# Late multi-query jobs apply values and output projection to 512 queries at once

## What was changed

From job 10 on, aO and aOP take all 512 queries: aO becomes one step per job with 12 matmuls of 512 columns (24 of 256 before), aOP one step with 3 matmuls of 512 columns (6 of 256 before), and the copy and the subtraction that make OH and OL are one each, of 512 columns. A job now fills a whole weight buffer, and the second such buffer (WH2, WL2) lies at the addresses of hh, OTH and hl, OTL of the local attention; the first job to fill it waits until the last reader of these is done. The order strings of PE, ACT, DVE and POOL and the bank string are new from about job 8 on.

```diff
+WIDE = 10
...
-    "O": ("aO", [(2 * b + 1,) for b in range(B)] + [(k,) for k in range(2 * B, 2 * NJ)]),
-    "P": ("aOP", [(k,) for k in range(2 * B, 2 * NJ)]), "Z": ("aOT", [(b,) for b in range(B)]),
+    "O": ("aO", [(2 * b + 1,) for b in range(B)] + [(k,) for k in range(2 * B, 2 * NJ) if k % 2 or k < 2 * WIDE]),
+    "P": ("aOP", [(k,) for k in range(2 * B, 2 * NJ) if k % 2 or k < 2 * WIDE]), "Z": ("aOT", [(b,) for b in range(B)]),
...
-        "SOQRSRPRSOSOPRSPRSRSORSPRSROROPRPOPF"),
...
+        "RPRSFSORSRQPSDSURSDRSOQRSPRSRSDSQRSORSRSPRSQSRORSRSPRSQSRORSRSPRSSRSRORSRSPRORRRPOPF"),
...
-        hh, hl = sb("hh", [P, 2, N], F32R), sb("hl", [P, 2, N], F32R)
+        with nc.sbuf_tensor("WH2", [P, NI, N], F32R) as WH2, nc.sbuf_tensor("WL2", [P, NI, N], F32R) as WL2:
+            pass
+        hh, OTH = sb("hh", [P, 2, N], F32R), sb("OTH", [P, 2, N], F32R)
+        hl, OTL = sb("hl", [P, 2, N], F32R), sb("OTL", [P, 2, N], F32R)
...
+        def wide(w, w2, j):
+            if (j - WIDE) % 2 == 0:
+                return w2
+            return w[:].rearrange("p a k h -> p (a k h)").rearrange("p (k q) -> p k q", k=NI)
...
-                        if half >= 2:
+                        if T // NI == WIDE:
+                            act.wait_ge(bank_filled, ring.filled(("wWO", U - 1), *[(k, U - 1, n) for k, m in (("wQK", NI), ("wVP", 2))
+                                                                                  for n in range(m)]))
+                        elif T // NI > WIDE:
+                            act.wait_ge(bank_filled, ring.filled(("aO", 2 * (T // NI - 2) + 1)))
+                        elif half >= 2:
...
-                        nc.scalar.copy(OH[:, hf % 2, :], ps[:, 0:H]).then_inc(act_used, 1)
+                        if hf // 2 >= WIDE:
+                            nc.scalar.copy(OH[:].rearrange("p a h -> p (a h)"), ps).then_inc(act_used, 1)
+                        else:
+                            nc.scalar.copy(OH[:, hf % 2, :], ps[:, 0:H]).then_inc(act_used, 1)
...
+                        elif hf // 2 >= WIDE:
+                            wh, wl = wide(WH, WH2, hf // 2), wide(WL, WL2, hf // 2)
+                            for k in range(NI):
+                                last = split_matmul(nc, ps, (VH[:, k, :], VL[:, k, :]), (wh[:, k, :], wl[:, k, :]),
+                                                    start=k == 0, stop=k == NI - 1)
...
-                        split_matmul(nc, y_ps[:, (hf % 2) * H:(hf % 2 + 1) * H], (w_h[:, o], w_l[:, o]),
-                                     (OH[:, hf % 2, :], OL[:, hf % 2, :]), start=first, stop=y_last[b] == item)\
+                        out, oh, ol = y_ps[:, (hf % 2) * H:(hf % 2 + 1) * H], OH[:, hf % 2, :], OL[:, hf % 2, :]
+                        if hf // 2 >= WIDE:
+                            out, oh, ol = y_ps[:], OH[:].rearrange("p a h -> p (a h)"), OL[:].rearrange("p a h -> p (a h)")
+                        split_matmul(nc, out, (w_h[:, o], w_l[:, o]), (oh, ol), start=first, stop=y_last[b] == item)\
```

More of the change, by code:

```diff
@@ L98 @@
         "gwdNdtdqrtrVQKQqrvStSfqSRSRQStqORSRSvPSOQRGPURSsRtSORDRsSPrtOtRrsPROStQrsSPSrpRsRpORSwPvlvrRsOSrQsPG"
[L99 to L102, removed]
-        "SOQRSRPRSOSOPRSPRSRSORSPRSROROPRPOPF"),
+        "RUbSGSUSDOrXSRQPSrDRgRgSgRONRddwdPvRvOSfPSOQRSPRSKSwSRQSRSRORSRPlROSGQPURSbSGSURSXQRSRORVRSPRSFSOQRS"
+        "PRSRDSDSRQRgRgRgSOSdSdSdQPSRORSNfPRSRSRQRSORSRSPRSGQURSRORSRDPSORSRQPSKSGRUSGRSOQRSPRSRSUSXQRSRORVRS"
+        "PRSFSOQRSPRSRDSDSRQRSRORSRSPSOQRSPRSRSGSUQRSRORSRSPRSNQRSRORSRDPSORSRQPSKSGRUSGRSOQRSPRSRSUSGQRSRORV"
+        "RPRSFSORSRQPSDSURSDRSOQRSPRSRSDSQRSORSRSPRSQSRORSRSPRSQSRORSRSPRSSRSRORSRSPRORRRPOPF"),
     "ACT": (
@@ L109 @@
         "RRQEtEqEORRvEEOQERGRERteOEReRErOtRrteROeEQrtErERpRpeOReEvvrROrEQGRebeEGOErEQRErRERgggEORNRvRvOEEOQRR"
[L110 to L113, removed]
+        "EKEEREQREREORREROGQERbEGEREQERREORVRYEREEOQRREREEREQRRRgggEOEEQEROERNERRERQEREORREREGEQRREORREEORREQ"
+        "KEGREGEREOQRREREEQERREORVRYREEEOQRREREEREQRREORREEEOQRREREGEQERREORRERENQERREORREEORREQKEGREGEREOQRR"
+        "EREEGQERREORVRYREEORREQEEREREOQRREREEQEROERREREQEROERREREQEROERREREEREROERREREORRROY"),
     "DVE": (
@@ L118 @@
         "qisvqsisdddiwimJqvqskqfissXqTisviiNwdddLqQVKQqSvSIfIqRSRSIQSIqORISRSvISIOQIRGUSRsISRsiOIRSiRIORssiRS"
[L119 to L124, removed]
+        "OiISQSIIRsRsiOSRwiIvmvRkSOIQssGRUSiSSiIGUIOSXITQISRNRSIRdIdOLwRdvRvROSfISIOQSRSRIKSIwSIRISQSIRRIORSR"
+        "mIRkOSGQUSIRSSIGIUSRQSIRIXRITORSVRSFSIRINIOQSRSRIRSISIRIQRRRSSdOSIdSQSIdIRIOSRILfSIRSRIRQSIRIOSRSIRS"
+        "IRGIUSQRIROSRRISIOSRRISQKSIGRSUSIRIGIOQSRSRSIRSIUQSIRIXRITORVSRSFSIRINIOQSRSRIRSISIRISQRIROSRSIRSIIO"
+        "QSRSRSIRSIGIUSQRIRIOSRSIRSIRLQSIRRIOSRRISIOSRRISQKSIGRSUSIRIGIOQSRSRSIRSIUIGSQRIRIORVRSFSIRIOSRRISQS"
+        "IUSIRISRIOQSRSRSIRSIIQSRIOSRSIRSIRIQSIROSRSIRSIRIQSIROSRSIRSIRSIISRIROSRSIRIRIORRROF"),
     "POOL": (
@@ L128 @@
         "aqdiqiJqinqamaJaiaqibqqinJqaiadadadmqiqiqibnTqaiaiaiaddqdqIIqIInIqIaIaIUIaiaIiIiiIIIiiImIUibIiUIITII"
-        "dIddIIIIIIImIUIbIIIIUITIIUIIIIIIIIIIIIdddIIIIIIIIUIIIIIIIIUIIIITIIIIUIIIIIIIIIIIIIIIIIUIIIIIUIIIIUII"
-        "IIIIIIIIIIIIIIIIIIIIIIIIII"),
+        "dIddIIIIIIIImIUIbIIUIIITIIIIIIIdIdIdIIIIIIIIIIUIIIIIUIIIIIUIIITIIIIIIIIIIIIIIUIIIIIIIIIIUIIIIIUIIIII"
+        "IIUIIIIIIIIIIIIIIIIIIIIIII"),
     "SP": (
@@ L141 @@
     "5324360235406342560354236054265364025360452630452635416230156325104326540125640523641502461340263450"
[L142 to L145, removed]
+    "2163451206352410365452430512460351246035124063512406352104653210645321065324106523014652301465230162"
+    "4530261452301645302164350216435021634052163405216340251630245163024516024351602415360241536024135602"
+    "4135602413560241536024153062415306241530624513064521306452130642513064152306415230641523064152306415"
+    "2306142530614235601423560143256014")
 class Plan:
@@ L347, in build @@
         wT = sb("wT", [P, 4, 4 * P])
-        OTH, OTL = sb("OTH", [P, 2, N], F32R), sb("OTL", [P, 2, N], F32R)
         wnegmax, wrowsum, winv = sb("wnegmax", [P, 8, 4]), sb("wrowsum", [P, 8, 4]), sb("winv", [P, 8, 4])
@@ L720, in _ @@
                             act.wait_ge(consts_set, 6)
-                        nc.scalar.copy(WH[:, half % 2, 0:n, q:q + P], ps[:, 0:n * P].rearrange("p (k q) -> p k q", q=P))\
-                            .then_inc(act_used, 1)
+                        if T // NI >= WIDE:
+                            dst = wide(WH, WH2, T // NI)[:, :, i * P:(i + 1) * P]
+                        else:
+                            dst = WH[:, half % 2, 0:n, q:q + P]
+                        nc.scalar.copy(dst, ps[:, 0:n * P].rearrange("p (k q) -> p k q", q=P)).then_inc(act_used, 1)
                     elif kind == "aO" and first_pass(item):
@@ L740, in _ @@
                         b = item[1]
-                        act.wait_ge(y_done, (2 * NQ + FC) * (b + 1))
+                        act.wait_ge(y_done, n_y[y_last[b]])
                         act.wait_ge(bank_filled, ring.filled(tok_before[("aYT", b)]))
@@ L922, in _ @@
                         dve.wait_ge(act_used, ring.act[item])
[L923 to L926, removed]
+                        high, low = WH[:, half % 2, 0:n, q:q + P], WL[:, half % 2, 0:n, q:q + P]
+                        if T // NI >= WIDE:
+                            high, low = (wide(w, w2, T // NI)[:, :, i * P:(i + 1) * P] for w, w2 in ((WH, WH2), (WL, WL2)))
+                        nc.vector.tensor_tensor(low, ps[:, 0:n * P].rearrange("p (k q) -> p k q", q=P), f32(high),
+                                                ALU.subtract).then_inc(dve_used, 1)
                     elif kind == "aO" and not first_pass(item):
@@ L929, in _ @@
                         dve.wait_ge(act_used, ring.act[item])
-                        nc.vector.tensor_tensor(OL[:, hf % 2, :], ps[:, 0:H], f32(OH[:, hf % 2, :]), ALU.subtract)\
-                            .then_inc(dve_used, 1)
+                        if hf // 2 >= WIDE:
+                            flat = lambda o: o[:].rearrange("p a h -> p (a h)")
+                            nc.vector.tensor_tensor(flat(OL), ps, f32(flat(OH)), ALU.subtract).then_inc(dve_used, 1)
+                        else:
+                            nc.vector.tensor_tensor(OL[:, hf % 2, :], ps[:, 0:H], f32(OH[:, hf % 2, :]), ALU.subtract)\
+                                .then_inc(dve_used, 1)
                     elif kind == "aG":
```

## The computation

```python
xn = _layernorm(x, axis=-1)
x = x + _L1_attn_ref(xn, ...) + _L1_ffn_ref(xn, ...)
...
def _L1_attn_ref(x, proj_q, proj_k, proj_v, proj_o):
    Q = jnp.einsum('bnd,hdk->bhnk', x, proj_q)
    K = jnp.einsum('bmd,dk->bmk', x, proj_k)
    V = jnp.einsum('bmd,dv->bmv', x, proj_v)
    logits = jnp.einsum('bhnk,bmk->bhnm', Q, K)
    weights = jax.nn.softmax(logits, axis=-1)
    O = jnp.einsum('bhnm,bmv->bhnv', weights, V)
    Y = jnp.einsum('bhnv,hdv->bnd', O, proj_o)
    return Y
```

## Where the time went without the edit

| | before |
|---|---|
| time, median of 3 runs | 731.69 us (731.2 to 732.35) |
| time of the profiled execution | 732.45 us |
| its span | 730.4 us |
| PE busy | 680.6 us (93%) |
| DVE busy | 592.1 us (81%) |
| ACT busy | 541.2 us (74%) |
| POOL busy | 500.3 us (69%) |
| matmuls (and weight loads) | 5848 (5848) |
| chain that ended last, by engine | PE 70%, DVE 12%, POOL 8%, ACT 6%, issue 4% |

### One profiled run, no edit

One profiled execution on the slowest core, in us unless ns is written; L12 is line 12 of the kernel. 1 busy time (PEld: TensorE's weight loads), 2 busy tenths in 40 slices (PEclk: granted clock), 3 DMA queues, 4 the chain that ended last, 5 costly groups with the idle time before them and its releaser, 6 DMA issues.

```text
span 730.4 us, 16442 instructions
## 1 busy us (share of the span) xinstructions
PE 680.6 (93%) x5848; PEld 569.7 (78%) x5848; DVE 592.1 (81%) x1323; ACT 541.2 (74%) x1508; POOL 500.3 (69%) x618
## 2 busy tenths in 40 slices
PE   5677999999899999989899999999999999999996
PEld 3456877767676777767688888898888998898995
DVE  5987878878787888879987797998788887887774
ACT  5557879888878898787778785676776667666663
POOL 5897978999889999999876464365354544544342
PEclk9688999999999999999999999999999999999999
DMA  6300000001110000210000000000000000000000
GB/s 213 109 23 1 3 23 23 24 1 45 27 29 2 24 22 24 70 40 24 23 1 2 23 1 1 2 1 15 1 1 2 15 1 1 1 1 16 1 1 15
DMA packets 14992, 15.65 MB, mean 21 GB/s; under 512 B 1728, under 2 KB 12736, under 8 KB 14912
## 3 DMA queue, kind: packets, MB, share of 16 engines
q1 hardware_dynamic: 14912, 14.61, 7.2%
HBM read 7.26 MB, written 1.05 MB: 11 GB/s over the span
## 4 chain that ended last, share of the span: by engine, by line
PE 70%; DVE 12%; POOL 8%; ACT 6%; issue 4%; DMA 0%; DVEq 0%; POOLq 0%; ACTq 0%
PE bank L221 15%; PE bank L223 14%; PE bank L222 14%; PE bank L1129 8%; PE bank L1268 3%; PE bank L1242 3%; PE bank L1251 2%; PE bank L1220 2%; ACT weights L705 2%; POOL rot L557 2%; DVE rot_b L987 2%; PE y_ps L221 2%; DVE sumsq L969 1%; PE y_ps L223 1%; PE y_ps L222 1%
## 5 line engine op out<-in xcount | busy, mean ns | idle before, releaser
L595 POOL TENSOR_TENSOR weights<-weights,inv 128x512 f32<-128x512 f32 (+3 forms) x144 | 143.4, 1006 | 124.2 <-DVE inv L916 124.0
L698 ACT ACTIVATE weights<-bank,negmax 128x512 f32<-128x512 f32 (+3 forms) x144 | 98.1, 682 | 38.8 <-issue 13.3
L721 ACT CAST WH<-bank 128x512 fp32r<-128x512 f32 (+3 forms) x144 | 82.1, 574 | 40.6 <-PE bank L1129 40.1
L923 DVE TENSOR_TENSOR WL<-bank,WH 128x512 fp32r<-128x512 f32 (+3 forms) x144 | 94.7, 660 | 17.8 <-PE bank L223 9.4
L909 DVE TENSOR_REDUCE negmax<-bank 128x1 f32<-128x512 f32 (+3 forms) x144 | 95.1, 660 | 6.5 <-PE bank L223 3.5
L705 ACT ACTIVATE weights<-bank,wnegmax 128x128 f32<-128x128 f32 x256 | 91.9, 389 | 6.2 <-DVE wnegmax L994 2.9
L557 POOL TENSOR_TENSOR rot<-rot,rot_b 128x512 f32<-128x512 f32 x64 | 82.1, 1282 | 14.8 <-DVE rot_b L987 14.5
L1129 PE MATMUL bank<-ident,weights 128*128 128x128 f32 x552 | 84.6, 274 | 1.9 <-ACT weights L698 1.3
L221 PE MATMUL bank<-WH,VH 128*128 128x256 f32 x280 | 81.8, 292 | 0.7 <-DVE WL L923 0.7
L222 PE MATMUL bank<-WL,VH 128*128 128x256 f32 x280 | 79.6, 284 | 0.0
L223 PE MATMUL bank<-WH,VL 128*128 128x256 f32 x280 | 79.5, 284 | 0.0
(11 more groups left out here) (185 smaller groups left out, 2031.8 us busy)
## 6 DMA issues: line engine op xcount, KB each, us to landing
V<-V SPq DMA_DIRECT2D x32, 192.0 KB, 2.9
V<-l_w_all_in SPq DMA_DIRECT2D x6, 259.5 KB, 2.9
gl<-l_w_all_in SPq DMA_DIRECT2D x6, 259.5 KB, 3.2
x_tok<-l_x_in SPq DMA_DIRECT2D x4, 256.0 KB, 5.4
out_dram<-x_tok SPq DMA_DIRECT2D x4, 256.0 KB, 2.3
KT<-l_rotary_in SPq DMA_DIRECT2D x1, 512.0 KB, 4.2
tables<-l_w_all_in SPq DMA_DIRECT2D x1, 512.0 KB, 3.6
tables<-l_w_all_in SPq DMA_DIRECT2D x1, 448.0 KB, 3.3
```

The lines of the kernel that those rows point to most:

```text
L595: nc.gpsimd.tensor_tensor(w, w, inv[:, T % 8:T % 8 + 1].to_broadcast([P, n]), ALU.mult)\
L698: nc.scalar.activation(weights[:, k, 0:n], ps[:, 0:n], ACT.Exp, bias=negmax[:, T % 8:T % 8 + 1], accum_out=rowsum[:, T % 8:T % 8 + 1]).the ...
L721: nc.scalar.copy(WH[:, half % 2, 0:n, q:q + P], ps[:, 0:n * P].rearrange("p (k q) -> p k q", q=P))\
L923: nc.vector.tensor_tensor(WL[:, half % 2, 0:n, q:q + P], ps[:, 0:n * P].rearrange("p (k q) -> p k q", q=P), f32(WH[:, half % 2, 0:n, q:q + ...
```

## On the chip

Change in run time: -0.27%.

| | before | after |
|---|---|---|
| time, median of 19 runs each, taken together | 732.93 us | 730.79 us |
| ratio, 95% interval | | 0.9973, 0.9965 to 0.9982 |
| time of the profiled execution | 732.45 us | 730.79 us |
| its span | 730.4 us | 728.7 us |

The kernel became 0.27% faster, about 2.0 us. Half of the matmuls for the values and the projection of the changed jobs are gone: 390 of the program's 5848. The page of the kernel after shows how little that is in busy time: 680.6 us of TensorE before, 675.8 us now. (A busy matmul in these records overlaps the next, so even the 4.8 us are not the gain.)

The account below looks back on a forecast made before the run. The prediction took TensorE to set the pace. 2.7 us saved by wider matmuls, less 0.7 us lost at the end, made about 2 us faster: 729.7 us, range 727.3 to 732.6 us.

Parts of the forecast that it names:

- TensorE pays by columns, so that halving the matmuls saves little: Values and projection matmuls: columns stay; two narrow ones cost 0.240 us against 0.230 us for one wide, about 0.01 us saved.
- the saving is 2.7 us, within 2.5 to 4 us: TensorE's values and projection: about 0.01 us for each of 15 pairs per job, over 26 jobs; 2.7 us taken.
- the shorter copies pay little, as ScalarE and VectorE have slack: OH and OL copies: a few tenths of a microsecond per job saved on VectorE and ScalarE, but the freed time pays little.
- the end gives back 0.7 us: Kernel's end: the whole last job does not pipeline as halves did; a charge of 0.7 us against the gain.
- 2.1 us were forecast: Behind the last transposes: wide aO about 1.3 us more, longer OH and OL, projection about 0.3 us; 2.1 us more together.
- these last transposes came earlier: Kernel's end: some 1.8 us of first-half aO and projection no longer precede the last transposes, if the softmax keeps up.
- coarser steps could open new waits in the full stretch, 735 us: Rival: TensorE waits about 0.15 us for each of 26 jobs, last transposes not earlier; about 735 us; slower had chance 0.18.

## Review

### Why the prediction was right, and where its terms were off

**The main cause.** The kernel became 2.0 us faster because TensorE, which sets the pace, is spared 390 matmuls: each costs about 6 ns beside its columns. Issuing the values and the projection of jobs 10 to 35 as 256-column matmuls again, with everything else of the change in place, took 733.15 us, the time of the kernel before (733.02 us); cutting as many further matmuls in two cost another 2.30 us.

**That TensorE pays by columns, so that halving the matmuls saves little:** right. A narrow matmul takes 0.1189 us of the stream and a wide one 0.2314 us.

**That the saving is 2.7 us, within 2.5 to 4 us:** the mechanism was right, the size a little high. It was read from one step of each kind, at two decimals: 0.008 to 0.010 us per pair, which over 390 pairs is 3.1 to 3.9 us. The 2.7 us and the lower end of 2.5 us do not follow from that; they were taken lower without a reason given, and came out near by luck. Over hundreds of starts the difference is 0.0064 us, 2.5 us in sum, and putting the narrow matmuls back alone cost 2.4 us. The upper end of 4 us was never there. The Trainium skill, "TensorE: Matmul & The Clock Gate", section "Back-to-back issue gap", gives an isolated warm matmul N/2.4 ns and a fixed 2.5 ns; by that the 390 would save about 1.0 us, an estimate from that page. The trace does not agree: 6.4 ns per matmul, and 231.4 ns for 512 columns where the page has 216 ns, in a stream of fp32r operands in which every matmul loads its weights anew. The measurement decides.

**That the shorter copies pay little, as ScalarE and VectorE have slack:** right in the main, since 3.9 us less work on each engine is worth only 0.8 us (731.58 us with the copies in halves, 730.79 us without), but the sum gave this term nothing, and 0.8 us is not nothing. By the traces 0.4 us of the loss lie at the end, where the last copies are waited for, and 0.6 us in the full stretch, where six projections start right behind the end of their OL and lose about 0.03 us each, and one group of transposes starts 0.30 us late; so the slack was not complete there. The timing alone is less sure: ratios to the kernel before of 0.9975 to 0.9994 with the copies in halves, 0.9965 to 0.9982 without, allow it to be near zero.

**That the end gives back 0.7 us:** the right direction, somewhat too small. TensorE waits 2.9 us from 705 us on before and 4.0 us after, 1.1 us more. From the start of the last four transposes of weights to the output's transposes it took 6.21 us before and 8.74 us after, 2.5 us more where 2.1 us were forecast. As forecast, these last transposes came earlier: counted from the transposes of an early batch near 439 us, up to which both kernels run alike, 276.91 us in place of 281.36 us; about 2.5 us of the difference are the denser stream. The step that was missed: the last three groups of transposes come together in the new order, from 715.05 us on, so the VectorE subtractions of their WL parts queue one behind another, and the values of the last job start only behind the last of them, at 718.47 us. That is 2.5 us behind the start of the last group (715.93 us), 2.2 us in the kernel before (720.16 to 722.32 us). Halves at the very end are worth having also in the new order: with job 35 alone in halves the kernel took 728.53 us, 2.3 us less.

**That coarser steps could open new waits in the full stretch, 735 us:** did not happen. Between 460 and 704 us the trace after has, like the one before, no wait of TensorE of over 0.15 us, and with the narrow matmuls in the new order the time was that of the kernel before, so no such cost shows.

That the net came out so exactly was luck, as the errors cancelled: the sum took 2.7 us for the width and charged 0.7 us for the end; the runs show about 2.4 us for the width, 0.6 us for the copies ahead of the end and 1.1 us lost to waits at the end, which is again about 2 us (a rough sum, as each term comes from another comparison). The forecast of 729.7 us stood on a kernel before of 731.69 us, a ratio of 0.9973; the measured pair is 730.79 and 732.93 us.

### What to carry to other kernels

Where TensorE's stream is full, count columns first and matmuls second: here halving 780 matmuls at constant columns was worth 2.4 us, 0.3% of the kernel. Read such a small difference from hundreds of starts, not from one step at two decimals. And when a step is made coarser for the sake of the stream, leave the last one of the program fine: behind it there is nothing to fill the wait, and here that alone was worth as much as the whole change.

### What the runs showed of the hardware

Right behind a group of four 128-column transposes a matmul looks dear and is not. The first matmul of a values step there takes 0.203 us to the next start in the kernel before (narrow, 0.1189 us otherwise) and 0.318 us in the kernel after (wide, 0.2314 us otherwise), means over 12 steps each: 0.085 us more at both widths. But its own start is recorded about as much earlier. PE's timeline of the kernel before shows it. Four transposes with more transposes behind them take 0.44 us from start to start; the next four, with a matmul behind them, only 0.35 us. That matmul takes 0.32 us to the next start, and the one behind it 0.23 us. The two sums, 0.35 + 0.32 and 0.44 + 0.23, are both 0.67 us: nothing is lost that two decimals can show. So a pace must not be read from a step that stands right behind a transpose.

```profile
438.80 0.60 PE L1069 MATMUL bank<-ident,tokbuf 128*128 128x128 f32 x4
439.24 0.60 PE L1129 MATMUL bank<-ident,weights 128*128 128x128 f32 x4
439.59 0.48 PE L221 MATMUL bank<-nH,w_h 128*128 128x512 f32 x1
439.91 0.39 PE L222 MATMUL bank<-nL,w_h 128*128 128x512 f32 x1
440.14 0.39 PE L223 MATMUL bank<-nH,w_l 128*128 128x512 f32 x1
```

Whether the 6 ns belong to the matmul or to the weight load that goes with each was not separated: in every run both were cut or doubled together.
